# Reciprocal square roots as a power on GpSimd in place of guess and Newton steps on VectorE, with a new order of the work

## The edit

The guess (a shift of the exponent by integer arithmetic) and three Newton steps, 10 linked instructions on DVE, are dropped. DVE now stops behind the variance (or, in `p0_norm`, the floor under the sum of squares) and signals POOL, which adds epsilon and raises to the power -1/2. The scheduler gets new durations, 360 priorities in place of 40, one swapped pair of windows, and a few more fixed orders between steps.

```diff
-            def guess(y, v):
-                return nc.vector.tensor_scalar(y.bitcast(I32), v.bitcast(I32), -0.5, RSQRT_GUESS, ALU.mult, ALU.add)
-            def newton(nt):
-                v, y, t = nt[:, 0, :], nt[:, 1, :], nt[:, 2, :]
-                for i in range(3):
-                    link(nc.vector.tensor_tensor(t, y, y, ALU.mult))
-                    link(nc.vector.scalar_tensor_tensor(out=t, in0=t, scalar=-0.5, in1=v, op0=ALU.mult, op1=ALU.mult))
-                    ins = nc.vector.scalar_tensor_tensor(out=y, in0=t, scalar=1.5, in1=y, op0=ALU.add, op1=ALU.mult)
...
             def ffn_aggr(n, b, k):
-                norm_input(f_mv, f_st, f_n, sem["ffn_r"], sem["ffn_var"])
+                aggregate(f_mv, f_st).then_inc(sem["ffn_var"], 1)
...
             def p0_norm(n, b):
-                link(nc.vector.tensor_scalar(norm[:, 0, :], norm[:, 0, :], 1e-24, None, ALU.max))
-                link(guess(norm[:, 1, :], norm[:, 0, :]))
-                link(newton(norm))
+                nc.vector.tensor_scalar(norm[:, 0, :], norm[:, 0, :], 1e-24, None, ALU.max).then_inc(sem["p0_norm"], 1)
...
         @block.gpsimd
+            def power(y, v):
+                return nc.gpsimd.tensor_tensor(y, v, minus_half[:].to_broadcast(list(y.shape)), ALU.pow)
+            def rsqrt(nt, mv):
+                link(nc.gpsimd.tensor_scalar(nt[:, 0, :], mv[:, :, 1], EPS, None, ALU.add))
+                return power(nt[:, 1, :], nt[:, 0, :])
+            def ffn_aggr(n, b, k):
+                pool.wait_ge(sem["ffn_var"], n + 1)
+                rsqrt(f_n, f_mv).then_inc(sem["ffn_r"], 1)
+            def p0_norm(n, b):
+                pool.wait_ge(sem["p0_norm"], n + 1)
+                power(norm[:, 1, :], norm[:, 0, :]).then_inc(sem["p0_inv"], 1)
...
 PARTS = {
-    "ffn_aggr": (("dve", 2020),),
-    "p0_norm": (("dve", 3270),),
-    "p0_res": (("pool", 7060),),
-    "m_xe": (("pool", 190),),
+    "ffn_aggr": (("dve", 300), ("pool", 500)),
+    "p0_norm": (("dve", 240), ("pool", 1500)),
+    "p0_res": (("pool", 4600),),
+    "m_xe": (("pool", 1272),),
...
 WINDOWS = [
-    ('S1', 0, 0), ('S1', 0, 1), ('S1', 0, 2), ('S1', 1, 0),
+    ('S1', 0, 0), ('S1', 0, 1), ('S1', 1, 0), ('S1', 0, 2),
...
-            t.step("p0_squares", b, tc, after=[("p0_qkv", b, tc)])
+            t.step("p0_squares", b, tc, after=[("p0_qkv", b, tc), ("p0_squares", b, tc - 1) if tc else None])
...
-        t.step("uts", *own, after=[sums[-1], state])
+        copied.append(t.step("uts", *own, after=[sums[-1], state] + copied[-1:]))
```

More of the change, by code:

```diff
@@ L38 @@
 QUADS = 3
-ZEROED = 14
+ZEROED = 15
 BANKS = 8
@@ L60 @@
 PARTS = {
-    "fold": (("pe", 640), ("dve", 400)),
+    "fold": (("pe", 640), ("dve", 440)),
     "masks": (("dve", 4410),),
@@ L66 @@
     "weights 2": (("sp", 4460),),
-    "ffn_stats": (("dve", 1050),),
-    "ffn_aggr": (("dve", 2020),),
[L69 to L75, removed]
-    "p0_res": (("pool", 7060),),
-    "p0_qkv": (("pe", 645), ("dve", 710)),
-    "p0_squares": (("act", 340),),
-    "p0_sums": (("dve", 600),),
@@ L80 @@
-    "p0_norm": (("dve", 3270),),
-    "p0_hi": (("dve", 1240), ("pool", 430)),
-    "p0_low": (("pool", 1080),),
-    "p0_dup": (("act", 620),),
+    "ffn_stats": (("dve", 900),),
+    "ffn_aggr": (("dve", 300), ("pool", 500)),
+    "ffn_xt": (("pe", 436), ("act", 480)),
+    "ffn_bias": (("pool", 1270),),
+    "ffn_y": (("pe", 890), ("dve", 525)),
+    "ffn_rest": (("dve", 520),),
+    "p0_stats": (("dve", 850),),
+    "p0_aggr": (("dve", 300), ("pool", 800)),
+    "p0_xt": (("pe", 436), ("act", 480)),
@@ L84 @@
+    "p0_res": (("pool", 4600),),
+    "p0_qkv": (("pe", 645), ("dve", 655)),
+    "p0_squares": (("act", 400),),
+    "p0_sums": (("dve", 720),),
+    "p0_norm": (("dve", 240), ("pool", 1500)),
+    "p0_hi": (("dve", 1140), ("pool", 600)),
+    "p0_low": (("pool", 1100),),
+    "p0_dup": (("act", 540),),
     "p0_op": (("pe", 436), ("act", 480)),
-    "st": (("pe", 320), ("act", 493)),
+    "st": (("pe", 320), ("act", 480)),
     "pv": (("pe", 890),),
     "sm": (("pe", 320), ("dve", 600)),
-    "uts S1": (("dve", 690),),
@@ L89 @@
[L89 to L102, removed]
@@ L103 @@
-    "m_pick": (("dve", 820), ("pool", 880)),
-    "m_gt": (("pe", 436), ("act", 440), ("sp", 4980)),
-    "m_xe": (("pool", 190),),
[L106 to L113, removed]
+    "uts S1": (("dve", 746),),
+    "uts S2": (("act", 480),),
@@ new lines @@
+    "uts L1": (("act", 850),),
+    "rows": (("pe", 436), ("dve", 600)),
+    "divide": (("dve", 1906),),
+    "state": (("act", 536),),
+    "turn": (("pe", 436), ("dve", 560)),
+    "o_t": (("pe", 436), ("act", 480)),
+    "o_y": (("pe", 890), ("dve", 660)),
+    "m_stats": (("dve", 900),),
+    "m_aggr": (("dve", 300), ("pool", 500)),
+    "m_xt": (("pe", 436), ("act", 485)),
+    "m_logits": (("pe", 890), ("dve", 545)),
+    "m_probs": (("act", 122), ("dve", 650)),
+    "m_index": (("dve", 1087),),
@@ L114 @@
+    "m_pick": (("dve", 427), ("pool", 1000)),
+    "m_gt": (("pe", 436), ("act", 477), ("sp", 5000)),
+    "m_xe": (("pool", 1272),),
+    "m_gu": (("pe", 864), ("act", 270), ("dve", 440)),
+    "m_up": (("dve", 415),),
+    "m_down": (("pe", 2016), ("dve", 310)),
+    "p1_stats": (("dve", 850),),
+    "p1_aggr": (("dve", 300), ("pool", 500)),
+    "p1_xt": (("pe", 436), ("act", 480)),
+    "p1_res": (("pool", 1270),),
+    "p1_qkv": (("pe", 645), ("dve", 650)),
     "p1_values": (("sp", 15980),),
-    "p1_hi": (("dve", 660), ("pool", 1230)),
@@ L116 @@
-    "p1_dup": (("act", 560),),
-    "p1_op": (("pe", 436), ("act", 640)),
+    "p1_hi": (("dve", 380), ("pool", 1274)),
+    "p1_dup": (("act", 530),),
+    "p1_op": (("pe", 436), ("act", 490)),
     "store": (("sp", 950),),
@@ L121 @@
 HURRY = {
-    ('ffn_stats', 0, 1): -7300, ('ffn_stats', 1, 1): 11000, ('fold',): -200, ('m_', 0, 0): 27500,
[6 rows of a table removed]
-    ('turn', 'L1', 1): -1100, ('turn', 'S2', 0): -700, ('turn',): -2600, ('uts', 'L1', 1): -16500,
-    ('uts', 'S1', 0): 41200, ('uts', 'S1', 1): 13700, ('uts', 'S2', 0): 3200, ('uts', 'S2', 1): -32400,
-    ('uts',): -67300,
+    ('di', 0, 1): -52200, ('di', 0, 2): 52000, ('di', 0, 3): 7600, ('di', 1, 0): -7100, ('di', 1, 1): 800,
+    ('di', 1, 3): -16200, ('divide', 0, 1): -15500, ('divide', 0, 2): -22400, ('divide', 0, 3): -1200,
@@ new lines @@
+    ('divide', 1, 0): 41300, ('divide', 1, 2): 6600, ('divide', 1, 3): 7200, ('ff', 0, 0): -67500,
+    ('ff', 0, 1): 9200, ('ff', 1, 0): 100, ('ff', 1, 1): -900, ('ffn_aggr', 0, 0): 4600,
+    ('ffn_aggr', 0, 1): 13400, ('ffn_aggr', 1, 0): -400, ('ffn_aggr', 1, 1): -4000, ('ffn_aggr',): -30100,
+    ('ffn_bias', 0, 0): 39300, ('ffn_bias', 0, 1): -20000, ('ffn_bias', 1, 0): 11400, ('ffn_bias', 1, 1): 5300,
+    ('ffn_bias',): 6600, ('ffn_rest', 0, 0): 29200, ('ffn_rest', 0, 1): -8700, ('ffn_rest', 1, 0): -25700,
@@ new lines @@
+    ('ffn_rest', 1, 1): 700, ('ffn_stats', 0, 0): 4900, ('ffn_stats', 0, 1): -200, ('ffn_stats', 1, 0): 9300,
+    ('ffn_stats', 1, 1): -3100, ('ffn_xt', 0, 0): -200, ('ffn_xt', 0, 1): -2800, ('ffn_xt', 1, 0): -22700,
+    ('ffn_xt', 1, 1): 2400, ('ffn_xt',): -8900, ('ffn_y', 0, 0): -4200, ('ffn_y', 1, 1): 24100,
[3 rows of a table added]
+    ('m_aggr', 0, 0): -28400, ('m_aggr', 0, 1): 14100, ('m_aggr', 1, 0): 25000, ('m_aggr',): -5400,
+    ('m_down', 0, 0): -300, ('m_down', 0, 1): -18100, ('m_down', 1, 0): 600, ('m_down', 1, 1): 26100,
@@ new lines @@
+    ('m_down',): -11800, ('m_gt', 0, 0): 900, ('m_gt', 0, 1): 46400, ('m_gt', 1, 0): -55600,
+    ('m_gt', 1, 1): -15700, ('m_gt',): -28100, ('m_gu', 0, 0): 3500, ('m_gu', 0, 1): -21200,
+    ('m_gu', 1, 0): -3800, ('m_gu', 1, 1): 16500, ('m_gu',): 100, ('m_index', 0, 0): 12100,
+    ('m_index', 0, 1): -31600, ('m_index', 1, 0): -1900, ('m_index', 1, 1): 5400, ('m_logits', 0, 0): -9200,
+    ('m_logits', 0, 1): 4900, ('m_logits', 1, 0): 29900, ('m_logits', 1, 1): -30800, ('m_logits',): 100,
+    ('m_pick', 0, 0): -24700, ('m_pick', 0, 1): -200, ('m_pick', 1, 0): 900, ('m_pick', 1, 1): 68800,
@@ new lines @@
+    ('m_pick',): -38600, ('m_probs', 0, 0): 11800, ('m_probs', 0, 1): -2100, ('m_probs', 1, 0): 100,
+    ('m_probs', 1, 1): -7600, ('m_probs',): -200, ('m_stats', 0, 0): -500, ('m_stats', 0, 1): -19200,
+    ('m_stats', 1, 0): 1300, ('m_stats', 1, 1): -11500, ('m_up', 0, 0): -30900, ('m_up', 0, 1): 21400,
+    ('m_up', 1, 0): -700, ('m_xe', 0, 1): 38200, ('m_xe', 1, 0): -7700, ('m_xe', 1, 1): 2000, ('m_xe',): -1500,
+    ('m_xt', 0, 0): -42600, ('m_xt', 0, 1): -200, ('m_xt', 1, 1): -25000, ('o_', 0, 0): -4800,
@@ L132 @@
+    ('o_', 0, 1): 5700, ('o_', 1, 0): -11000, ('o_t', 0, 0): -11600, ('o_t', 1, 0): -27400,
+    ('o_t', 1, 1): -19200, ('o_t',): -300, ('o_y', 0, 0): 8400, ('o_y', 0, 1): -7700, ('o_y', 1, 0): -3000,
[46 rows of a table added]
+    ('state', 0, 1): -1500, ('state', 0, 2): -28300, ('state', 0, 3): -4200, ('state', 1, 1): -29900,
[6 rows of a table added]
```

(65 more changed lines are left out.)

## The program it belongs to

```python
# x: (16, 512, 128); NH = 16 heads of 8
x = x + 0.5 * _L0_ffn_ref(_layernorm(x), ...)   # x @ W.T + b + (x @ V_r) @ C.T
x = x + _L0_attn_ref(_layernorm(x), ...)        # own layernorm, q and k divided by their norm,
                                                # two rounds of softmax(state @ k) @ v, x @ Wo
x = x + 0.5 * _L0_ffn_ref(_layernorm(x), ...)
x = x + 0.5 * _L1_ffn_ref(_layernorm(x), ...)   # top-2 of 8 experts and a shared one
x = x + _L1_attn_ref(_layernorm(x), ...)        # masked attention, 16 heads
x = x + 0.5 * _L1_ffn_ref(_layernorm(x), ...)

def _layernorm(x, axis=-1, eps=1e-05):
    m = jnp.mean(x, axis=axis, keepdims=True)
    v = jnp.var(x, axis=axis, keepdims=True)
    return (x - m) / jnp.sqrt(v + eps)

def _l2norm(x):
    n = jnp.linalg.norm(x, axis=-1, keepdims=True)
    return x / jnp.maximum(n, EPS_NORM)
```

## Where the time went without the edit

| | |
|---|---|
| median of 3 runs | 454.12 us (453.82 to 455.07) |
| the profiled execution's own time | 454.11 us |
| its span on the slowest core | 452.3 us (all cores: 444.3 to 452.3) |
| PE busy | 421.1 us, of it 48.2 us matmuls on the blank operand |
| DVE busy | 353.6 us |
| ACT busy | 276.4 us |
| POOL busy | 84.8 us |

### One profiled run, no edit

The page is one execution under the profiler, slowest core; times in us unless marked ns, Lnnn a source line. Parts: engine busy times, 40 slices in busy tenths (PEclk is TensorE's granted clock), DMA queues, the critical chain, the costliest instruction groups (busy, mean ns, idle before and its releaser), DMA issues.

```text
span 452.3 us, 7718 instructions; the slowest of 8 cores (444.3 to 452.3 us)
## 1 busy us (share of the span) xinstructions
PE 421.1 (93%) x2754; PEld 247.7 (55%) x2754; DVE 353.6 (78%) x950; ACT 276.4 (61%) x561; POOL 84.8 (19%) x98
## 2 busy tenths in 40 slices
PE   8839998999999979999999979999999999998997
PEld 8735424433333433487648758663635544577877
DVE  4897489899878798999267769989879998377391
ACT  1215998988899977845555004457986488942140
POOL 8340302000000010072013027001000010251450
PEclk9976999999999998999999689999999999999999
DMA  4800000000000000430001070000100041000500
GB/s 110 210 0 0 2 2 0 1 0 1 2 0 2 0 1 3 110 101 1 1 3 27 3 192 16 1 2 3 24 2 0 2 155 56 1 1 4 233 1 23
DMA packets 11390, 14.71 MB, mean 33 GB/s; under 512 B 6004, under 2 KB 9524, under 8 KB 11224
## 3 DMA queue, kind: packets, MB, share of 16 engines
q1 hardware_dynamic: 11352, 14.22, 11.4%
HBM read 13.03 MB, written 0.60 MB: 30 GB/s over the span
## 4 chain that ended last, share of the span: by engine, by line
PE 58%; DVE 30%; issue 8%; DMA 1%; SPq 1%; POOL 1%; ACT 1%; DVEq 0%
PE ps L922 16%; PE ps L942 8%; PE ps L989 8%; DVE shift L1391 7%; PE ps L904 7%; PE ps L791 6%; PE ps L1000 6%; DVE hid L1470 3%; DVE th L1463 3%; PE ps L785 3%; PE ps L863 2%; DMA bo<-in_bo 1%; DVE uts L1354 1%; SPq L727 1%; DVE uts L1367 1%
## 5 line engine op out<-in xcount | busy, mean ns | idle before, releaser
L1060 ACT ACTIVATE probs<-ps 128x512 f32<-128x512 f32 x384 | 201.9, 618 | 45.5 <-PE ps L904 37.7
L1391 DVE TENSOR_REDUCE shift<-ps 128x1 f32<-128x512 f32 x256 | 161.3, 683 | 18.5 <-PE ps L942 15.5
L922 PE MATMUL ps<-probs,v 128*32 128x512 f32 x768 | 102.3, 610 | 1.4 <-issue 0.8
L904 PE MATMUL ps<-qT,kT 32*128 32x512 f32 x384 | 93.4, 503 | 1.6 <-ACT qT L1017 0.7
L942 PE MATMUL ps<-kT,qT 32*128 32x512 f32 x256 | 78.4, 498 | 1.7 <-DVE shift L1391 0.6
L989 PE MATMUL ps<-xe,w_sb 128*128 128x256 f32 x288 | 68.1, 392 | 4.2 <-POOL xe L1582 3.7
L904 PEld LDWEIGHTS ps<-qT,kT 32*128 32x128 f32 x384 | 38.4, 186 | 47.2 <-ACT probs L1060 21.5
L989 PEld LDWEIGHTS ps<-xe,w_sb 128*128 128x128 f32 x288 | 53.9, 194 | 17.4 <-POOL xe L1582 6.0
L1124 ACT ACTIVATE th<-ps 128x256 f32<-128x256 f32 x72 | 27.6, 386 | 55.1 <-PE ps L989 53.2
L1582 POOL TENSOR_TENSOR xe<-xT_m,G 128x512 f32<-128x512 f32 x36 | 45.6, 1272 | 80.6 <-PE ps L989 37.1
L942 PEld LDWEIGHTS ps<-kT,qT 32*128 32x128 f32 x256 | 31.1, 184 | 50.8 <-ACT probs L1060 16.4
(11 more groups left out here) (168 smaller groups left out, 370.8 us busy)
## 6 DMA issues: line engine op xcount, KB each, us to landing
G<-gates_dram SPq DMA_DIRECT2D x12, 768.0 KB, 8.3
w_sb<-in_w SPq DMA_DIRECT2D x1, 1152.0 KB, 8.8
w_sb<-in_w SPq DMA_DIRECT2D x1, 576.0 KB, 10.5
v<-v_tok SPq DMA_DIRECT2D x32, 18.0 KB, 1.9
X<-in_x SPq DMA_DIRECT2D x2, 256.0 KB, 5.1
out<-X SPq DMA_DIRECT2D x2, 256.0 KB, 3.2
wqkv<-in_wqkv SPq DMA_DIRECT2D x2, 192.0 KB, 4.1
bqkv<-in_bqkv SPq DMA_DIRECT2D x2, 192.0 KB, 5.6
```

The costliest lines, as they stand in the source:

```text
L904: nc.tensor.matmul(bank, kT[b][rows, g * S + kc * P:g * S + (kc + 1) * P], qT[b][rows, g * S:(g + 1) * S], start=True, stop=True).then_inc ...
L922: ins = nc.tensor.matmul(bank[ROWS * j:ROWS * (j + 1), :], v[:, at:at + ROWS], probs[:, n % QUADS, j, :], start=(kc == 0), stop=(kc == TC ...
L1060: nc.scalar.activation(probs[:, quad % QUADS, lane[key], :], side_bank(key), ACT.Exp).then_inc(sem["exp_done"], 1)
L1391: nc.vector.tensor_reduce(negative[:, tc, at:at + 1], side_bank(key), AX_X, ALU.max, negate=True).then_inc(sem["sm_read"], 1)
```

## Measured

The edit cost 4.0% of the run time.

The changed kernel takes 474.55 us (470.92 to 480.36, 4 runs) against 454.6 us before (4 runs): a ratio of 1.0402, 95% interval 1.0322 to 1.0483. It is slower by 4.0%, and the time lies 22.5 us above the upper end of the range that was given.

What follows compares the result with a forecast made beforehand. PE was busy 421.1 of 452.3 us, but short DVE steps, 30% of the chain that ended last, held it between full stretches. Gains of 10, about 3 and 1 us made 14 us: 440 us predicted, range 428 to 452 us.

Steps and rivals of the forecast that it cites:

- the price of a root on POOL: 14 powers on POOL, estimated from its small operations: 0.5 us with the addition for small ones, 1.5 us for 128x128.
- the whole gain of 14 us: Whole kernel: 10 us from roots on the chain, about 3 us from DVE's full stretches, 1 us from the gate stretch.
- 1 us for each of about ten roots: Roots on the chain that ended last: each taken as 1 us shorter, together 10 us.
- What DVE gives up: Guess, nine Newton instructions, 14 times, with epsilon additions: 32.4 us of DVE's 353.6 us.
- The latency of a small root: Latency of a root: from 1.8 to 3.3 us down to about 0.8 us with the signals; ffn loses part again.
- the split into 10 and 3 us: 10 us from about ten roots on the chain, about 3 us from what DVE saves in its full stretches.
- That short DVE work sets the end: Between stretches of full PE, successive short DVE steps hold projections and row maxima; DVE is 30% of the last-ending chain.
- The order, priced at a gain of 1 us: Gate stretch: the new order may cover a little of its 11.2 us of waiting, 1 us.
- The rival: Roots queue behind POOL's 1.27 us expert multiplications, row maxima start late: 459 us; slower by over 0.3% had chance 0.11.
- The wait for the gates: Gate stretch: 11.2 us of waiting stays whatever the roots cost; the new order may cover 1 us of it.

## Looking back

### Why the prediction was wrong

The main cause of the measured 4% is the power on a 128x128 operand on POOL: 20.76 us each, twice, where floor, guess and Newton steps on DVE took 3.5 us up to the first use. DVE and, behind it, PE stood still for nearly all of each power: 39.7 and 38.9 us for the two. With the two put back on DVE alone, the small powers and the new order kept, the kernel took 442.1 us, 3.3% under the time before. The same two powers put alone into the old kernel took it from 455.7 to 492.4 us.

- The step that failed is the price of a root on POOL, "from POOL's small operations I estimate 0.5 us with the addition for the small ones and 1.5 us for 128x128". Additions and multiplications do not price a power. The small ones took 1.04 us and 0.23 us for epsilon, 1.27 us in place of 0.5; the large ones 20.76 us in place of 1.5. The second miss is 2 x 19.3 = 38.5 us, more than the whole gain of 14 us that was forecast, and turned the sign. In spite of the first, the kernel without the large powers ended 2 us from the 440 us that were predicted.
- That the prediction let both kinds into one term, "1 us for each of about ten roots", hid that two of the roots work on 32 times the elements of the smallest. At 158 ns for each element of a partition (1.04 us at 4, 1.67 us at 8) that is 20.6 us for 128, and 20.76 us was measured. The range had no case in which a power costs by the element.
- What DVE gives up was read rightly: 32.4 us were summed, and between the new order with all roots on DVE (357.4 us busy on core 3) and the changed kernel (324.8 us on core 4) it is 32.6 us.
- The latency of a small root was to fall to 0.8 us. From the end of the variance to the root of an expert block it fell from 2.2 us (168.07 to 170.25 in the kernel before) to 1.4 us (161.87 to 163.30 with the small powers). How much of the measured gain is this latency, and how much the 23.8 us of DVE time that the small powers free, was not separated, so the split into 10 and 3 us is not shown.
- That short DVE work sets the end held too: the 12 small roots moved alone, in the old order, brought 11.6 us, and with the new order 13.6 us (455.73 to 442.1), against 14 us predicted for all. The agreement is partly luck, since the 14 us counted the two large roots as gains and priced the small ones at less than half of what they took.
- The order, priced at a gain of 1 us, is two things. Alone, with all roots as Newton steps on DVE, it costs 2.6% (468.4 us); with the small powers it is level with the old order (442.1 against 443.3 us, ratios 0.9672 and 0.9743 whose intervals overlap). That it is fitted to a DVE that goes on to row maxima while POOL makes the root fits one place of the timelines and is not shown for the whole.
- The rival, roots that queue on POOL behind expert multiplications of 1.27 us, gave the right side for the wrong reason. The first large power started 0.1 us after its input was there, and POOL had been waiting for both. Of the 12 small ones 10 waited for DVE's variance, one stood behind POOL's clearing of buffers at the start and only one behind an expert multiplication (core 4).
- The wait for the gates, which was to stay at 11.2 us or lose 1 us of it, shows as POOL's idle time before the first expert multiplication of a block. In the second block, from which the 11.2 us come, it was 7.1 to 11.4 us on the eight cores before and 8.0 to 12.8 us in the changed kernel, so it stayed. In the first block it fell from 12.3 to 16.6 us to 8.3 to 10.1 us. The new order with all roots on DVE has 8.0 to 12.9 us there and was slower all the same, so what this wait is worth in time is not shown.
- The clock, which the prediction left out, fell where PE stood still: to 0.59 and 0.74 in the two stretches with the large powers, from 0.86 and 1.00 in the same stretches with those roots on DVE. It is a small part of the bill. On core 4 the same 2690 matmuls kept PE busy for 408.3 us with the large powers and for 406.8 us without, 1.5 us more, while its idle time went from 22.1 to 54.8 us.

The Trainium skill's page "GPSIMD Engine Reference", section "3.1 Elementwise — side-by-side cycle accounting", gives 4497 ns for a two-input addition of 2048 elements per partition on this engine; from that an estimate is 2.2 ns for each. The two-input multiplication of this kernel, 1.27 us for 512, is near it with 2.5 ns. The power's 158 ns is some 60 times what the multiplication takes.

### What to carry to other kernels

Price each function on each engine from a row of that function; where no row has it, the range must hold the case in which it costs per element and not per instruction, and the largest operand decides. A function that is slow per element may still pay on small operands, if the engine it leaves has other work to put in its place: moving only the 12 small roots brought 2.6% here. An order that was made for one set of durations can cost under another, here 2.6%: measure the order and the move apart.

### What the hardware showed beyond that

The power on POOL took 1.036 us for 128x4, 1.67 us for 128x8 and 20.76 us for 128x128, and repeated within 0.01 us. An estimate from the two small sizes is 0.40 us and 158 ns for each element of a partition.

An instruction of DVE can be held while POOL works on SBUF. Beside a bias addition, which took 1.40 us there, a two-input subtraction on 128x128 took 1.25 us, and 0.29 us without one; the guess on 128x4 took 1.29 us beside one of 1.28 us, and 0.17 us elsewhere. During the second large power the same subtraction took 0.29 us. DVE of the old order with small powers, first beside the addition and then without it:

```profile
158.21 1.25 DVE L1357 TENSOR_TENSOR qstack<-st,qstack 128x128 fp32r<-128x128 f32 x1
...
165.24 0.29 DVE L1357 TENSOR_TENSOR qstack<-st,qstack 128x128 fp32r<-128x128 f32 x1
```

And DVE of the changed kernel inside the power from 69.86 to 90.62 us:

```profile
69.98 0.43 DVE L1411 TENSOR_TENSOR st<-uts,rden 128x128 f32<-128x128 f32 x1
...
70.77 0.29 DVE L1415 TENSOR_TENSOR qstack<-st,qstack 128x128 fp32r<-128x128 f32 x1
```

The Trainium skill's page "GPSIMD Engine Reference", section "1. Specifications", has the two engines share their SBUF interfaces, with contention for DVE instructions that have two SBUF inputs or run in a 2-port mode. The subtraction, whose two inputs lie in SBUF, agrees with that beside the addition. The guess has one input, and no run here shows whether it runs in such a mode. Beside the power only the multiplication (0.43 us where 0.29 us is usual) shows anything of it, and why the power does not hold the subtraction stays open.

The clock comes back behind the work, not with it. Changed kernel, core 4, behind the first large power:

```profile
25.00:45.00 20.00, 0.21 (x2) 0.01 (x1) 1.74 (x4) 0.62 (x1) 18.74 (x2) 0.61 0.00 0
45.00:50.00 5.00, 2.65 (x7) 1.68 (x8) 3.36 (x4) 1.23 (x3) 3.28 (x4) 0.50 0.00 0
50.00:55.00 5.00, 5.00 (x29) 3.82 (x27) 4.53 (x19) 3.21 (x7) 2.51 (x3) 0.66 0.00 0
55.00:60.00 5.00, 4.99 (x35) 1.94 (x33) 4.07 (x19) 5.00 (x12) 0.36 (x2) 1.00 0.00 0
```

PE takes up work at 45.3 us at the lower of its two levels, 1.2 GHz (0.50), and is back at 2.4 GHz only in the stretch from 50 to 55 us.
